# An expert-gather kernel: the dots, the scaling and the sum over a unit's slots in wide VectorE instructions

## The chip, the cores and the metric

The kernel runs on one core of a Trainium2 chip. The metric is the device time of one execution in microseconds (us). All arrays are float32 unless a shape says otherwise.

## The reference

64 batches of 256 frames pass through a tower. What matters here is the second of its blocks, a product-key layer of experts; N is 85 tokens a batch, D is 128.

```python
h = tokens(x)                                   # [64, 85, 128]
h = h + linear_attention(layernorm(h))          # block 0
# block 1, for each token q = layernorm(h)[n], H = 8 heads, K = 8:
s, idx = top_k(sub_scores, K)                   # two halves of 128 keys a head
best_s, best_pos = top_k(all 64 sums of pairs, K)
indices = ...                                   # H*K = 64 rows of 128*128
w_down, w_up = w_down_embed[indices], w_up_embed[indices]
x = einsum('nd,nhkd->nhk', q, w_down)           # the dots
vals = gelu(x) * softmax(best_s)
out = einsum('nhk,nhkd->nd', vals, w_up)        # the scaling and the sum
h = h + out
h = h + causal_linear_attention(layernorm(h))   # block 2, 8 heads of 64
h = h + two_of_eight_experts(layernorm(h))      # block 3, 128 -> 512 -> 128
```

## The kernel before

The 64 batches are one alone and 21 groups of three (NB = 3, 255 tokens). The three batches of a group are packed by DMAs into two tiles of 128 and 127 tokens, one token a partition, for block 1; so there are 43 tiles. Each tile has 64 gathered rows a token, in 4 units of UR = 16 rows (UNITS = 4). A row of the table is w_down and w_up side by side, 256 numbers.

`ring[128, 4, 16, 256]` has one place a unit. GpSimd issues an indirect DMA for each of the 64 rows of a tile: each brings one row for each of the 128 tokens. Before the gathers of unit u it waits until unit u of the tile before is summed (u_sum), and before a tile until its indices are there (t_idx, made by VectorE in t_decode, L1191).

A unit then goes through these hands. VectorE, unit_dots: 16 instructions at L1214, each multiplies a w_down row of `ring` by the token's query `qrep` (in PSUM, bank_q) and sums it into a column of `xu`; the profile shows each as a CUSTOM_DVE_ANT_0 and a short read of the accumulator. ScalarE, unit_gelu (L854): gelu of the 16 sums. VectorE, unit_share (L1220): times the softmax share, into `vu`. ScalarE, unit_scale (L860): 16 instructions, each scales a w_up row in place. TensorE, unit_sum (L533): four products with the identity, of 512 columns each, that add up four rows at a time in the bank `U`. After the tile's fourth unit VectorE's end_tile reduces U from 4 x 128 to 128 (L1225), adds the residual (L1233), and DMAs take the tile back to the layout by batch.

The order on each engine is written out by hand in a `step(s, nxt, cur, att, moe)`: step s works at once on the front end of group s+1 (nxt), the units of group s's two tiles t0 = 2s-1 and t0+1 (cur), block 2 of group s-1 (att) and block 3 of group s-2 (moe), interleaved in small pieces. Every engine runs its list strictly in order and waits by semaphores. On VectorE the eight unit_dots of a step stand between: gates and t_normalise (L1125 to L1134); t_best, t_pairs (L1161) and t_decode (L1189, L1191) of the next tile; block 2's normalise, l_queries (L1242), l_mask (L1256) and l_divide (L1268 to L1273); block 3's experts (L1366); t_share (L1197, on `es`); pool_scores (L1286, on `pw`). a_add (L1118) makes `h1`, which DMAs pack into `h1p` for t_normalise. `Chain` counts the instructions of one such list on a semaphore: `wait()` waits for all so far, `wait(1)` for all but the last.

Of the kernel before, what the change touches and what calls it, by code (L numbers as in the profile page):

```python
# [9 lines left out]
ALU = mybir.AluOpType  # L10
ACT = mybir.ActivationFunctionType
AX = mybir.AxisListType
# [4 lines left out]
N = 85  # L17
D = 128
KIN = CTX * FEAT // 2
HEADS, EXP, TOPK = 8, 128, 8  # L20
ROW = 2 * D
# [8 lines left out]
NB = 3  # L30
# [3 lines left out]
UNITS = 4  # L34
UR = HEADS * TOPK // UNITS
# [7 lines left out]
def tower(nc, xg, xl, tok_w, tok_b, wv_t, wth_t, pq_w, pq_b, pkeys, table, aq, ak, av, ao, abo,  # L43
          pool_w, pool_b, gate_w, gate_b, w1, b1, w2, b2, out, out_last):
    ctx = ExitStack()
    with ctx:
# [6 lines left out]
        def sem(name):  # L53
            return ctx.enter_context(nc.semaphore(name))
# [21 lines left out]
        ident = sb("ident", [128, 128])  # L76
# [43 lines left out]
        ring = sb("ring", [128, UNITS, UR, ROW])  # L120
# [5 lines left out]
        xu = sb("xu", [128, UR])  # L126
        th = sb("th", [128, UR])
        vu = sb("vu", [128, UNITS, UR])
# [17 lines left out]
        att = qt  # L146
# [18 lines left out]
        U = bank("bank_u")  # L165
# [3 lines left out]
        qrep = Q[:, 0:2 * D].rearrange("p (j d) -> p j d", j=2)  # L169
# [36 lines left out]
        t_es = sem("t_es")  # L206
        t_ee = sem("t_ee")
        gathered = [sem(f"gathered{u}") for u in range(UNITS)]
        u_arg = sem("u_arg")
        u_th = sem("u_th")  # L210
        u_v = sem("u_v")
# [71 lines left out]
        def first(v):  # L283
            return isinstance(v, int) and v <= 0
# [182 lines left out]
        def _(pe):  # L467
# [56 lines left out]
                    mm(S[c % 2][0:rows, :], qt_s[:, 0:rows], ck[:, cols], start=True, stop=False)  # L524
                    mm(S[c % 2][0:rows, :], ones3[:, 0:rows], cb3[:, cols], start=False, stop=True).then_inc(t_sc_ps, 1)  # L525

            def unit_sum(t, u, rows):

                pe.wait_ge(u_up, t * UNITS + (u + 1))
                if u == 0 and not first(t):  # L530
                    pe.wait_ge(t_red, t)
                for c in range(UR // 4):
                    ins = mm(U[0:rows, :], ident[0:rows, 0:rows], ring[0:rows, u, 4 * c:4 * c + 4, D:ROW],  # L533
                             start=(u == 0 and c == 0), stop=(u == UNITS - 1 and c == UR // 4 - 1))
                ins.then_inc(u_sum, 1)

            def l_turn(g, nb):
                pe.wait_ge(l_z2, g + 1)
                if not first(g):
# [174 lines left out]
            def step(s, nxt, cur, att, moe):  # L714
                t0 = s * 2 - 1
                rows = 128 if cur == NB else N

                if moe:
                    spread_gates(s - 2, moe)
                if cur == NB:  # L720
                    t_turn(t0 + 1, 128)
                    t_scores(t0 + 1, 128)
                if moe:
                    experts(s - 2, moe, 1, 2)
                if cur == NB:
                    unit_sum(t0, 0, 128)

                if moe:
                    experts(s - 2, moe, 2, 3)

                if nxt:
                    a_tokens(s + 1, nxt)
                if moe:
                    experts(s - 2, moe, 3, 4)
                if cur == NB:
                    unit_sum(t0, 1, 128)
                if att:
                    if isinstance(s, int) and s == 1:
                        pe.wait_ge(late_loaded, LATE - 16)
                    l_turn(s - 1, att)  # L740
                    l_queries(s - 1, att, (0, 1))
                if moe:
                    experts(s - 2, moe, 4, 5)

                if att:
                    l_queries(s - 1, att, (2,))
                    l_keys(s - 1, att, 0)
                if nxt:
                    a_gram_of(s + 1, nxt)
                if cur == NB:  # L750
                    unit_sum(t0, 2, 128)
                if nxt:
                    a_values(s + 1, nxt)
                    a_kv_of(s + 1, nxt)
                    a_out(s + 1, nxt)
                if att:
                    l_keys(s - 1, att, 1)
                    l_values(s - 1, att)
                    l_queries_turn(s - 1, att)

                if att:
                    l_scores(s - 1, att, 0)
                if nxt:
                    t_turn(t0 + 2, 128)
                if att:
                    l_weighted(s - 1, 0)
                if nxt:
                    t_scores(t0 + 2, 128)
                if att == NB:
                    l_scores(s - 1, att, 1)  # L770
                if cur == NB:
                    unit_sum(t0, 3, 128)
                if att == NB:
                    l_weighted(s - 1, 1)
                    l_scores(s - 1, att, 2)

                if moe:
                    experts(s - 2, moe, 5, 6)
                if att == NB:
                    l_weighted(s - 1, 2)  # L780
                if cur:
                    unit_sum(t0 + 1, 0, rows)
                if moe:
                    experts(s - 2, moe, 6, 7)

                if att:
                    l_out(s - 1, att)
                if moe:
                    experts(s - 2, moe, 7, E)
                if cur:  # L790
                    unit_sum(t0 + 1, 1, rows)

                if att:
                    l_turn_out(s - 1, att)
                if cur:
                    unit_sum(t0 + 1, 2, rows)
                if att:
                    route(s - 1, att)
                    experts(s - 1, att, 0, 1)
                if cur:  # L800
                    unit_sum(t0 + 1, 3, rows)

            run_steps(pe, step)

# [2 lines left out]
        def _(act):  # L807
# [44 lines left out]
            def unit_gelu(t, u, rows):  # L852
                act.wait_ge(u_arg, t * UNITS + (u + 1))
                act.activation(th[0:rows, :], xu[0:rows, :], ACT.Gelu_apprx_tanh).then_inc(u_th, 1)  # L854

            def unit_scale(t, u, rows):
                act.wait_ge(u_v, t * UNITS + (u + 1))
                for k in range(UR):
                    up = ring[0:rows, u, k, D:ROW]
                    ins = act.activation(up, up, ACT.Copy, scale=vu[0:rows, u, k:k + 1])  # L860
                ins.then_inc(u_up, 1)

            def l_turn(g, nb):
                n = nb * N
# [78 lines left out]
            def step(s, nxt, cur, att, moe):  # L943
# [2 lines left out]

                if cur == NB:
                    unit_gelu(t0, 0, 128)
                    unit_scale(t0, 0, 128)
                if moe:  # L950
                    spread_gates(s - 2, moe)
                if cur == NB:
# [6 lines left out]
                if moe:  # L959
                    experts(s - 2, moe, 1, 3)  # L960
                if cur == NB:
                    unit_scale(t0, 1, 128)
                    t_soft(t0 + 1, 128)
                if nxt:
                    a_rows(s + 1, nxt)
# [2 lines left out]
                    unit_gelu(t0, 2, 128)  # L968
                if moe:
                    experts(s - 2, moe, 3, 4)  # L970
                if cur == NB:
                    unit_scale(t0, 2, 128)
                if att:
                    l_turn(s - 1, att)
                if moe:
# [15 lines left out]
                    unit_gelu(t0 + 1, 0, rows)  # L991
                if att:
                    l_values(s - 1, att)
                if cur == NB:
                    unit_scale(t0, 3, 128)
                if nxt:
                    t_turn(t0 + 2, 0, 128)
                    t_scores(t0 + 2, 128)
                if cur:
                    unit_gelu(t0 + 1, 1, rows)  # L1000
                    unit_scale(t0 + 1, 0, rows)

                if moe:
                    experts(s - 2, moe, 5, 6)
# [2 lines left out]
                    l_out(s - 1, att)  # L1007
                if nxt:
                    t_keep(t0 + 2, 0, 128)
                if cur:  # L1010
                    unit_scale(t0 + 1, 1, rows)

                if cur:
                    unit_gelu(t0 + 1, 2, rows)
# [1 line left out]
                    experts(s - 2, moe, 7, E)  # L1016
                if nxt:
                    t_soft(t0 + 2, 128)
                if cur:
                    unit_scale(t0 + 1, 2, rows)  # L1020

                if att:
                    l_turn_out(s - 1, att)
# [2 lines left out]
                    unit_gelu(t0 + 1, 3, rows)  # L1026
                if att:
                    pool_soft(s - 1, att)
                if cur:
                    unit_scale(t0 + 1, 3, rows)  # L1030
                if att:
                    gate_soft(s - 1, att)
                    experts(s - 1, att, 0, 1)
# [2 lines left out]


        A_SHORT, L_SHORT = 14, 39
        A_STEPS, T_STEPS, L_STEPS, R_STEPS = 18, 76, 55, 13

        @block.vector
        def _(dve):
# [162 lines left out]

            def unit_dots(t, j, u, rows, latest=None):
                r = slice(0, rows)
                dve.wait_ge(gathered[u], t * (UR * 16) + UR * 16)
                if latest is not None:
                    dve.wait_ge(t_qrep, latest + 1)  # L1210
                dve.sem_inc(carried)
                for k in range(UR):
                    w = ring[r, u, k, 0:D]
                    ins = dve.tensor_tensor_reduce(w, w, qrep[r, j, :], 1.0, 0.0, ALU.mult, ALU.add, xu[r, k:k + 1])  # L1214
                ins.then_inc(u_arg, 1)

            def unit_share(t, j, u, rows):
                r = slice(0, rows)
                dve.wait_ge(u_th, t * UNITS + (u + 1))
                tt(vu[r, u, :], th[r], smh[r, j, u * UR:u * UR + UR], ALU.mult).then_inc(u_v, 1)  # L1220

            def end_tile(t, g, j, rows):
                r = slice(0, rows)
# [170 lines left out]
            def step(s, nxt, cur, att, moe):  # L1394
# [4 lines left out]
                    unit_dots(t0, 0, 0, 128)  # L1399
                if moe:  # L1400
                    gates(s - 2, moe)
                if cur == NB:
                    unit_share(t0, 0, 0, 128)
                if att:
                    end_tile(t0 - 1, s - 1, 1, 128 if att == NB else N)
                if cur == NB:
                    tc = t_normalise(t0 + 1, s, 1, 128)

# [36 lines left out]
                    a_add(s + 1, nxt)  # L1445
                if moe:
                    experts(s - 2, moe, 4, 5)
                if cur:
                    unit_share(t0 + 1, 1, 0, rows)
                if nxt:  # L1450
# [13 lines left out]
                    l_divide(s - 1, 1, lc)  # L1464
                if cur:
                    unit_share(t0 + 1, 1, 1, rows)
                if cur == NB:
                    end_tile(t0, s, 0, 128)
                if att == NB:
                    l_mask(s - 1, 2)  # L1470
                if nxt:
# [83 lines left out]
```

## Time and profile before

| | |
|---|---|
| median of 3 runs | 3660.34 us (3660.33 to 3662.58) |
| profiled execution | 3656.89 us, span 3655.1 us |
| busy: TensorE, VectorE, ScalarE, GpSimd | 2703.0, 2134.3, 1983.2, 2631.4 us |
| TensorE's granted clock, mean | 0.802 |
| gathers on GpSimd | 2752 |

The span runs from the first to the last instruction. Busy time is the time in which an engine ran instructions; on GpSimd it is the time of the gathers' instructions, not of the data's travel. Idle time of an engine is listed with the instruction that came next and what released it.

### The profile page before, as it was taken

The numbers are of one execution on the slowest core, as the hardware profiler recorded it, in microseconds if no ns is written. First come the engines' busy times: TensorE is split into PE (matmuls) and PEld (weight loads), VectorE is DVE, ScalarE is ACT, GpSimd is POOL, SyncE is SP. The second block draws the span as 40 slices with busy tenths as digits, with TensorE's granted clock in tenths as the row PEclk, the third lists the DMA queues.
The fourth block names the chain that finished last, engine by engine and source line by source line (L and its number), as shares of the span: only waits on it lengthen the run. The fifth ranks groups of instructions, "written<-read, shape, count | busy, mean of one in ns | idle before, by whom it ended". The sixth has DMA issues, their size and how long they took to land.

```text
span 3655.1 us, 44785 instructions
## 1 busy us (share of the span) xinstructions
PE 2703.0 (74%) x10631; PEld 1690.4 (46%) x10631; DVE 2134.3 (58%) x13273; ACT 1983.2 (54%) x5053; POOL 2631.4 (72%) x2772
## 2 busy tenths in 40 slices
PE   4455768777786877778687767778777877778688
PEld 3132545454454545445454544545454544545366
DVE  4345565565666566566656556666655666665543
ACT  1334465555556565555656555565655655555554
POOL 3777777777777777777777777777777777777740
PEclk7566788888888887787888788888877888878788
DMA  3234343444444444443434434343444444443420
GB/s 98 81 107 109 107 109 107 110 111 107 111 106 109 107 110 111 108 110 106 110 106 110 111 108 111 107 109 107 110 108 111 110 107 110 107 110 107 108 66 4
DMA packets 155446, 380.09 MB, mean 104 GB/s; under 512 B 50602, under 2 KB 66860, under 8 KB 154924
## 3 DMA queue, kind: packets, MB, share of 16 engines
q0 software_dynamic: 135168, 358.12, 37.1%
q1 hardware_dynamic: 20012, 19.10, 1.7%
q8 instruction: 85, 1.39, 0.2%
q14 instruction: 181, 1.48, 0.1%
HBM read 368.62 MB, written 2.79 MB: 102 GB/s over the span
## 4 chain that ended last, share of the span: by engine, by line
POOL 65%; issue 22%; PE 9%; DVE 2%; ACT 2%; DMA 1%; SPq 0%; POOLq 0%; DVEq 0%; ACTq 0%
POOL ring L456 65%; PE bank_u L533 1%; PE bank_x L679 1%; PE bank_x L675 1%; PE bank_s L524 1%; PE bank_l L609 1%; PE bank_l L617 1%; PE bank_l L605 1%; DVE ring L1214 1%; DMA ring<-in_table_dram,idx 1%; PE bank_l L571 0%; ACT ht L921 0%; ACT ring L860 0%; PE bank_l L584 0%; ACT vx L809 0%
## 5 line engine op out<-in xcount | busy, mean ns | idle before, releaser
L456 POOL DMA_INDIRECT ring<-in_table_dram,idx x2752 | 2628.9, 955 | 892.4 <-issue 889.3
L1214 DVE CUSTOM_DVE_ANT_0 ring<-ring,bank_q 128x128 f32<-128x128 f32 (+1 forms) x2752 | 587.7, 283 | 708.3 <-DMA ring<-in_table_dram,idx 703.4
L860 ACT ACTIVATE ring<-ring,vu 128x128 f32<-128x128 f32 (+1 forms) x2752 | 820.7, 389 | 81.3 <-DVE vu L1220 81.3
L533 PE MATMUL bank_u<-ring,ident 128*128 128x512 f32 (+1 forms) x1376 | 763.5, 706 | 104.0 <-ACT ring L860 104.0
L675 PE MATMUL bank_x<-z3t,w_s 128*128 128x255 f32 (+1 forms) x1408 | 439.8, 447 | 230.4 <-ACT ht L921 230.4
L921 ACT ACTIVATE ht<-bank_x,b_s 128x255 f32<-128x255 f32 (+1 forms) x704 | 289.3, 463 | 449.9 <-PE bank_x L675 448.0
L533 PEld LDWEIGHTS bank_u<-ring,ident 128*128 128x128 f32 (+1 forms) x1376 | 312.5, 233 | 459.2 <-issue 332.9
L675 PEld LDWEIGHTS bank_x<-z3t,w_s 128*128 128x128 f32 x1408 | 294.7, 222 | 336.0 <-ACT ht L921 253.7
L679 PE MATMUL bank_x<-ht,w_s 128*128 128x255 f32 (+1 forms) x1408 | 357.1, 399 | 23.5 <-ACT ht L921 23.5
L679 PEld LDWEIGHTS bank_x<-ht,w_s 128*128 128x128 f32 x1408 | 280.4, 205 | 78.4 <-ACT ht L921 38.0
L524 PE MATMUL bank_s<-ck,qt_s 128*128 128x512 f32 (+1 forms) x344 | 254.5, 832 | 13.4 <-ACT qt_s L809 13.4
L809 ACT ACTIVATE sc<-bank_s 128x512 f32<-128x512 f32 (+1 forms) x172 | 102.7, 597 | 233.3 <-PE bank_s L525 233.3
L1214 DVE DVE_READ_ACCUMULATOR2_ANT xu<- 128x1 f32 (+1 forms) x2752 | 227.5, 83 | 0.3
L854 ACT ACTIVATE th<-xu 128x16 f32<-128x16 f32 (+1 forms) x172 | 37.0, 215 | 339.2 <-DVE xu L1214 338.2
L571 PE MATMUL bank_l<-av_s,z2t 128*85 128x512 f32 x128 | 99.7, 905 | 141.6 <-ACT vx L809 141.0
L926 ACT ACTIVATE eo<-bank_x,b_s 128x255 f32<-128x255 f32 (+1 forms) x176 | 82.2, 467 | 159.4 <-PE bank_x L679 159.4
L854 ACT ACT_TABLE_LOAD x125 | 160.4, 1283 | 2.2
L1144 DVE MAX8 s<-sc 128x8 f32<-128x128 f32 (+1 forms) x688 | 140.8, 276 | 5.4 <-ACT sc L809 5.4
L524 PEld LDWEIGHTS bank_s<-ck,qt_s 128*128 128x128 f32 (+1 forms) x344 | 88.6, 273 | 96.5 <-issue 53.8
L921 ACT ACT_TABLE_LOAD x103 | 132.1, 1283 | 1.8
L1366 DVE SCALAR_TENSOR_TENSOR acc<-eo,gb,acc 128x85 f32<-128x85 f32 x448 | 110.9, 301 | 31.3 <-ACT eo L926 24.7
L617 PEld LDWEIGHTS bank_l<-vx,sm 85*85 85x85 f32 x1024 | 113.3, 196 | 13.5 <-issue 10.3
(197 smaller groups left out, 3531.1 us busy)
## 6 DMA issues: line engine op xcount, KB each, us to landing
ring<-in_table_dram,idx POOLq DMA_INDIRECT x2752
w_s<-in_w_dram SPq DMA_DIRECT2D x2, 2048.0 KB
x_s<-in_xg_dram SPq DMA_DIRECT2D x21, 191.2 KB, 4.2
out_dram<-acc SPq DMA_DIRECT2D x21, 127.5 KB
h1p<-h SPq DMA_DIRECT2D x43, 42.5 KB
h<-h2p SPq DMA_DIRECT2D x43, 42.5 KB
ring<-in_pq_w_dram SPq DMA_DIRECT2D x1, 512.0 KB, 3.5
ring<-in_pkeys_dram SPq DMA_DIRECT2D x1, 512.0 KB, 4.2
```

Of the source, the lines that this page charges most:

```text
L456: pool.indirect_dma_start(ring[0:rows, u, k, :], None, table, bass.IndirectOffsetOnAxis(ap=idx[0:rows, j, c:c + 1], axis=0)).then_inc(gath ...
L524: mm(S[c % 2][0:rows, :], qt_s[:, 0:rows], ck[:, cols], start=True, stop=False)
L533: ins = mm(U[0:rows, :], ident[0:rows, 0:rows], ring[0:rows, u, 4 * c:4 * c + 4, D:ROW], start=(u == 0 and c == 0), stop=(u == UNITS - 1 a ...
L617: ins = mm(G[odd][0:N, m * (LD + 1):(m + 1) * (LD + 1)], sm[:, odd, m, :], vx[:, b, 2 * m + odd, :], start=True, stop=True)
L675: ins = mm(X[i % 2][:, m * n:m * n + n], w1_s[:, e, k * D:(k + 1) * D], x, start=True, stop=True)
L679: ins = mm(X[i % 2][:, 0:n], w2_s[:, e, m, :], ht[:, e % 2, m, 0:n], start=(m == 0), stop=(m == HB - 1))
L854: act.activation(th[0:rows, :], xu[0:rows, :], ACT.Gelu_apprx_tanh).then_inc(u_th, 1)
L860: ins = act.activation(up, up, ACT.Copy, scale=vu[0:rows, u, k:k + 1])
L921: ins = act.activation(ht[:, e % 2, k, 0:n], X[i % 2][:, m * n:m * n + n], ACT.Gelu, bias=b1_s[:, e, k:k + 1])
L1144: ch.did(dve.max(s8[r, i, :], sc[r, i, :]))
L1214: ins = dve.tensor_tensor_reduce(w, w, qrep[r, j, :], 1.0, 0.0, ALU.mult, ALU.add, xu[r, k:k + 1])
L1366: ins = stt(acc[:, b, :], eo[:, e % EO, b, :], gb[:, b, e:e + 1], before[:, b, :], ALU.mult, ALU.add)
```

## The change

TensorE's unit_sum and ScalarE's unit_scale are removed with all their calls. VectorE's unit_dots becomes two products of 8 rows (128 x 1024) with the query repeated, in place, and two reductions into `xu`, with the Chain u_dve between them. VectorE's unit_share goes on, after `vu`, with one product of all 16 w_up rows with `vu` repeated (128 x 2048, in place) and one reduction over the 16 rows, read with a stride, into the unit's own 128 columns of `U`. So U holds a partial sum for each unit in place of one for each row modulo four, and end_tile reduces it as before. end_tile of the tile before moves ahead of unit_share(t0, 0), and end_tile of tile t0 moves from after unit_share(t0+1, 1) to before unit_share(t0+1, 0). The semaphores u_v, u_up and u_sum stay, and are now raised by VectorE.

```diff
@@ -524,16 +525,6 @@
                     mm(S[c % 2][0:rows, :], qt_s[:, 0:rows], ck[:, cols], start=True, stop=False)
                     mm(S[c % 2][0:rows, :], ones3[:, 0:rows], cb3[:, cols], start=False, stop=True).then_inc(t_sc_ps, 1)
 
-            def unit_sum(t, u, rows):
-
-                pe.wait_ge(u_up, t * UNITS + (u + 1))
-                if u == 0 and not first(t):
-                    pe.wait_ge(t_red, t)
-                for c in range(UR // 4):
-                    ins = mm(U[0:rows, :], ident[0:rows, 0:rows], ring[0:rows, u, 4 * c:4 * c + 4, D:ROW],
-                             start=(u == 0 and c == 0), stop=(u == UNITS - 1 and c == UR // 4 - 1))
-                ins.then_inc(u_sum, 1)
-
             def l_turn(g, nb):
                 pe.wait_ge(l_z2, g + 1)
                 if not first(g):
...
-                if cur == NB:
-                    unit_sum(t0, 0, 128)
...
@@ -852,13 +827,6 @@
             def unit_gelu(t, u, rows):
                 act.wait_ge(u_arg, t * UNITS + (u + 1))
                 act.activation(th[0:rows, :], xu[0:rows, :], ACT.Gelu_apprx_tanh).then_inc(u_th, 1)
-
-            def unit_scale(t, u, rows):
-                act.wait_ge(u_v, t * UNITS + (u + 1))
-                for k in range(UR):
-                    up = ring[0:rows, u, k, D:ROW]
-                    ins = act.activation(up, up, ACT.Copy, scale=vu[0:rows, u, k:k + 1])
-                ins.then_inc(u_up, 1)
 
             def l_turn(g, nb):
                 n = nb * N
...
                 if cur == NB:
                     unit_gelu(t0, 0, 128)
-                    unit_scale(t0, 0, 128)
...
-        A_STEPS, T_STEPS, L_STEPS, R_STEPS = 18, 76, 55, 13
+        A_STEPS, T_STEPS, U_STEPS, L_STEPS, R_STEPS = 18, 76, 3, 55, 13
...
@@ -1205,19 +1160,33 @@
 
             def unit_dots(t, j, u, rows, latest=None):
                 r = slice(0, rows)
+                ch = Chain(dve, u_dve, t * UNITS + u, U_STEPS)
                 dve.wait_ge(gathered[u], t * (UR * 16) + UR * 16)
                 if latest is not None:
                     dve.wait_ge(t_qrep, latest + 1)
-                dve.sem_inc(carried)
-                for k in range(UR):
-                    w = ring[r, u, k, 0:D]
-                    ins = dve.tensor_tensor_reduce(w, w, qrep[r, j, :], 1.0, 0.0, ALU.mult, ALU.add, xu[r, k:k + 1])
-                ins.then_inc(u_arg, 1)
+                half = UR // 2
+                for i in range(2):
+                    w = ring[r, u, i * half:i * half + half, 0:D]
+                    ch.did(tt(w, w, qrep[r, j, :].unsqueeze(1).to_broadcast([rows, half, D]), ALU.mult))
+                for i in range(2):
+                    ch.wait(1)
+                    sums = dve.tensor_reduce(xu[r, i * half:i * half + half], ring[r, u, i * half:i * half + half, 0:D],
+                                             AX.X, ALU.add)
+                    if i == 0:
+                        ch.did(sums)
+                    else:
+                        sums.then_inc(u_arg, 1)
+                ch.end()
 
             def unit_share(t, j, u, rows):
                 r = slice(0, rows)
                 dve.wait_ge(u_th, t * UNITS + (u + 1))
                 tt(vu[r, u, :], th[r], smh[r, j, u * UR:u * UR + UR], ALU.mult).then_inc(u_v, 1)
+                dve.wait_ge(u_v, t * UNITS + (u + 1))
+                up = ring[r, u, :, D:ROW]
+                tt(up, up, vu[r, u, :].unsqueeze(2).to_broadcast([rows, UR, D]), ALU.mult).then_inc(u_up, 1)
+                dve.wait_ge(u_up, t * UNITS + (u + 1))
+                dve.tensor_reduce(U[r, u * D:u * D + D], up.rearrange("p k d -> p d k"), AX.X, ALU.add).then_inc(u_sum, 1)
 
             def end_tile(t, g, j, rows):
                 r = slice(0, rows)
@@ -1399,10 +1368,10 @@
                     unit_dots(t0, 0, 0, 128)
                 if moe:
                     gates(s - 2, moe)
+                if att:
+                    end_tile(t0 - 1, s - 1, 1, 128 if att == NB else N)
                 if cur == NB:
                     unit_share(t0, 0, 0, 128)
-                if att:
-                    end_tile(t0 - 1, s - 1, 1, 128 if att == NB else N)
                 if cur == NB:
                     tc = t_normalise(t0 + 1, s, 1, 128)
 
@@ -1445,6 +1414,8 @@
                     a_add(s + 1, nxt)
                 if moe:
                     experts(s - 2, moe, 4, 5)
+                if cur == NB:
+                    end_tile(t0, s, 0, 128)
                 if cur:
                     unit_share(t0 + 1, 1, 0, rows)
                 if nxt:
@@ -1464,8 +1435,6 @@
                     l_divide(s - 1, 1, lc)
                 if cur:
                     unit_share(t0 + 1, 1, 1, rows)
-                if cur == NB:
-                    end_tile(t0, s, 0, 128)
                 if att == NB:
                     l_mask(s - 1, 2)
                 if nxt:
```

## Rows read from the trace of the kernel before

**Rows 1.** The page, busy us, share and instructions of each engine.

```profile
PE 2703.0 (74%) x10631; PEld 1690.4 (46%) x10631; DVE 2134.3 (58%) x13273; ACT 1983.2 (54%) x5053; POOL 2631.4 (72%) x2772
```

**Rows 2.** Groups on GpSimd: operands, count, busy us, mean ns, idle us before, releasers.

```profile
L456 POOL DMA_INDIRECT ring<-in_table_dram,idx x2752 | 2628.9, 955 | 892.4 <-issue 889.3 <-PE bank_u L533 3.0
```

**Rows 3.** Timeline of GpSimd: start us, us, instruction, idle us before.

```profile
57.79 1.30 POOL L456 DMA_INDIRECT ring<-in_table_dram,idx  x1 [54.40 <-issue]
...
1014.47 0.95 POOL L456 DMA_INDIRECT ring<-in_table_dram,idx  x1 [0.30 <-issue]
...
3523.76 0.94 POOL L456 DMA_INDIRECT ring<-in_table_dram,idx  x1 [0.30 <-issue]
```

**Rows 4.** Groups of VectorE, ScalarE and TensorE, whole span.

```profile
L1214 DVE CUSTOM_DVE_ANT_0 ring<-ring,bank_q 128x128 f32<-128x128 f32 (+1 forms) x2752 | 587.7, 283 | 708.3 <-DMA ring<-in_table_dram,idx 703.4 <-DVE smh L1201 4.1 <-issue 0.4
...
L1189 DVE TENSOR_REDUCE iab<-hit 128x128 f32<-128x1024 f32 (+1 forms) x43 | 52.5, 1220 | 1.5
...
L1161 DVE TENSOR_TENSOR pair<-s 128x512 f32<-128x512 f32 (+1 forms) x43 | 29.9, 695 | 0.8
L1225 DVE TENSOR_REDUCE usum<-bank_u 128x128 f32<-128x512 f32 (+1 forms) x43 | 29.2, 678 | 6.1 <-PE bank_u L533 6.1
...
L860 ACT ACTIVATE ring<-ring,vu 128x128 f32<-128x128 f32 (+1 forms) x2752 | 820.7, 389 | 81.3 <-DVE vu L1220 81.3
...
L533 PE MATMUL bank_u<-ring,ident 128*128 128x512 f32 (+1 forms) x1376 | 763.5, 706 | 104.0 <-ACT ring L860 104.0
```

**Rows 5.** VectorE by stretch: us, busy us, then clock, DMA share, GB/s.

```profile
1073.70:1098.40 24.70, 23.16 (x137) 1.00 0.41 103
...
sum 162.50, DVE 98.31; mean DVE 12.29
```

**Rows 6.** Waits of VectorE in that step: us, times, longest us.

```profile
DVE ring L1214 <- DMA ring<-in_table_dram,idx: 28.7, 6, 14.6
DVE pw L1286 <- PE bank_l L651: 6.0, 1, 6.0
DVE den L1197 <- ACT es L850: 5.7, 1, 5.7
DVE st L1125 <- DMA h1p<-h: 5.1, 1, 5.1
DVE mx L1242 <- PE bank_l L553: 3.7, 1, 3.7
```

**Rows 7.** Timeline of GpSimd and VectorE around three pair products.

```profile
200.92 0.95 POOL L456 DMA_INDIRECT ring<-in_table_dram,idx  x1 [0.30 <-issue]
...
201.53 0.69 DVE L1161 TENSOR_TENSOR pair<-s 128x512 f32<-128x512 f32 x1
...
1005.06 0.69 DVE L1161 TENSOR_TENSOR pair<-s 128x512 f32<-128x512 f32 x1
...
1005.13 1.45 POOL L456 DMA_INDIRECT ring<-in_table_dram,idx  x1 [0.30 <-issue]
...
2056.08 1.17 POOL L456 DMA_INDIRECT ring<-in_table_dram,idx  x1 [0.30 <-issue]
...
2056.40 0.68 DVE L1161 TENSOR_TENSOR pair<-s 128x512 f32<-128x512 f32 x1
```

**Rows 8.** Timeline around a reduction, and around products with an input in PSUM.

```profile
1011.24 1.22 DVE L1189 TENSOR_REDUCE iab<-hit 128x128 f32<-128x1024 f32 x1
...
1011.97 0.95 POOL L456 DMA_INDIRECT ring<-in_table_dram,idx  x1 [0.30 <-issue]
...
1084.48 0.95 POOL L456 DMA_INDIRECT ring<-in_table_dram,idx  x1 [0.30 <-issue]
...
1084.87 0.92 DVE L1256 TENSOR_TENSOR sm<-bank_l,causal 85x340 f32<-85x340 f32 x2
```

**Rows 9.** Timeline: a tile's indices ready, and its first gather.

```profile
1098.19 0.23 DVE L1191 SCALAR_TENSOR_TENSOR idx<-iab 128x64 uint32<-128x64 f32 x1
...
1112.81 0.94 POOL L456 DMA_INDIRECT ring<-in_table_dram,idx  x1 [0.30 <-issue]
```

More of the change, by code:

```diff
@@ L208, in tower @@
         gathered = [sem(f"gathered{u}") for u in range(UNITS)]
+        u_dve = sem("u_dve")
         u_arg = sem("u_arg")
@@ L734, in step @@
                     experts(s - 2, moe, 3, 4)
-                if cur == NB:
-                    unit_sum(t0, 1, 128)
                 if att:
@@ L749, in step @@
                     a_gram_of(s + 1, nxt)
-                if cur == NB:
-                    unit_sum(t0, 2, 128)
                 if nxt:
@@ L770, in step @@
                     l_scores(s - 1, att, 1)
-                if cur == NB:
-                    unit_sum(t0, 3, 128)
                 if att == NB:
@@ L780, in step @@
                     l_weighted(s - 1, 2)
-                if cur:
-                    unit_sum(t0 + 1, 0, rows)
                 if moe:
@@ L789, in step @@
                     experts(s - 2, moe, 7, E)
-                if cur:
-                    unit_sum(t0 + 1, 1, rows)
                 if att:
                     l_turn_out(s - 1, att)
-                if cur:
-                    unit_sum(t0 + 1, 2, rows)
                 if att:
@@ L799, in step @@
                     experts(s - 1, att, 0, 1)
-                if cur:
-                    unit_sum(t0 + 1, 3, rows)
             run_steps(pe, step)
@@ L961, in step @@
                 if cur == NB:
-                    unit_scale(t0, 1, 128)
                     t_soft(t0 + 1, 128)
@@ L970, in step @@
                     experts(s - 2, moe, 3, 4)
-                if cur == NB:
-                    unit_scale(t0, 2, 128)
                 if att:
@@ L993, in step @@
                     l_values(s - 1, att)
-                if cur == NB:
-                    unit_scale(t0, 3, 128)
                 if nxt:
@@ L1000, in step @@
                     unit_gelu(t0 + 1, 1, rows)
-                    unit_scale(t0 + 1, 0, rows)
                 if moe:
@@ L1010, in step @@
                 if cur:
-                    unit_scale(t0 + 1, 1, rows)
-                if cur:
                     unit_gelu(t0 + 1, 2, rows)
@@ L1018, in step @@
                     t_soft(t0 + 2, 128)
-                if cur:
-                    unit_scale(t0 + 1, 2, rows)
                 if att:
@@ L1028, in step @@
                     pool_soft(s - 1, att)
-                if cur:
-                    unit_scale(t0 + 1, 3, rows)
                 if att:
@@ L1466, in step @@
                     unit_share(t0 + 1, 1, 1, rows)
-                if cur == NB:
-                    end_tile(t0, s, 0, 128)
                 if att == NB:
```

## The prediction

> **What bounds the kernel now.** I read the page's busy shares first. TensorE and GpSimd stand at 74% and 72%, VectorE at 58%, ScalarE at 54% [rows 1]. No engine looks full, so the share alone decides nothing.
>
> The GpSimd group of the gathers settles it [rows 2]. Its 2752 gathers are busy 2628.9 us at 955 ns each. Of the 892.4 us idle ahead of them only 3.0 us has a releaser (TensorE's sum of a unit). The rest is "issue", time in which the engine waited for nothing that the profile shows. The timeline tells what that is: a gather takes 0.95 us, then 0.30 us pass, then the next begins, so they start every 1.25 us [rows 3]. The first starts at 57.8 us and the last ends at 3523.76 + 0.94 = 3524.7 us. GpSimd is thus saturated for 3466.9 us, 95% of the span, and 130 us of tail follow. Whatever lengthens a gather lengthens the kernel. What is taken from TensorE or ScalarE in that stretch gains nothing.
>
> A step (two tiles, 128 gathers) costs GpSimd 128 x 1.251 = 160 us. VectorE stays behind it with room: it waited 703.4 us for gathered rows [rows 4].
>
> **The change, part by part.** A unit is 16 gathered rows; there are 43 x 4 = 172.
>
> *Removed.* ScalarE's scaling, 820.7 / 172 = 4.77 us a unit, and TensorE's identity products, 763.5 / 172 = 4.44 us a unit [rows 4]. Both are off the bound, so I give them nothing directly. What they do is shorten waits of VectorE (below).
>
> *The dots.* They take 587.7 / 172 = 3.42 us a unit now. The new ones are two products and two reductions of 128x1024. The trace has a reduction of exactly that size at 1220 ns [rows 4]. A product of 128x512 takes 695 ns [rows 4], which by (1220 - 695) / 512 = 1.025 ns an element makes 1220 ns for 1024 too. Neighbours overlap by about 0.07 us when one does not wait for the other (the L1214 operations show 283 ns each against a pace of 214), so 4 x 1.22 - 3 x 0.07 = 4.67 us: +1.25 us on VectorE. The products' second operand is qrep in PSUM, as it is now.
>
> *The scaling and the sum.* One product of 128x2048, `ring` by `vu`, both in SBUF, and one reduction of 128x2048. By the same slope, 1.22 + 1024 x 1.025 ns = 2.27; I take 2.29. With two waits on itself that is 4.65 us more, or 5.9 us a unit with the dots, 47 us a step.
>
> *Does VectorE still keep up?* In one step (974.2 to 1136.7) it is busy 98.3 of 162.5 us and waits 28.7 us for gathered rows [rows 5, 6]. The other 133.8 us would become 181 us. But its other waits of that step shrink. The 5.1 us for the packed `h1p` [rows 6] pass while the new 4.65 us run, since unit_share stands between a_add and t_normalise. The same holds for 5.7 us on `es`, which besides come behind a 4.77 us scaling on ScalarE that goes. `pw` (6.0) and `mx` (3.7) hang on copies of ScalarE queued behind a scaling; I expect some 5 and 3.7 back, and 1 of the small ones. That is 20 us: 161 us a step, an estimate. The densest part is between dots(t1,1) and dots(t1,2), 24.7 us with 23.2 busy [rows 5]. It becomes some 29 us, and the next two parts catch up. The indices are ready at 1098.4 us against a gather at 1112.8, 14 us of room [rows 9], of which the change uses 5 to 8.
>
> *The product and the gathers.* This is the term that counts. The pair product L1161 also has two SBUF tensors as inputs, is of the same operation, and takes 0.69 us. At 1005.06 it covers a gather's start: that gather takes 1.45 us in place of 0.95 and ends 0.82 us after the product's end (1005.75 to 1006.58) [rows 7]. At 2056.40 it begins 0.32 us into a gather, which takes 1.17 and ends 0.17 us after the product [rows 7]. Read backwards from 0.946, a gather has two points, at about 0.13 and 0.78 us, at which it stands still until the product is done. A product that fits between two points does nothing: the one at 201.53 begins 0.61 us into a gather and ends after it at 202.22, and the gather takes 0.95 [rows 7]. A reduction of 1.22 us over a gather's first half leaves it at 0.95, and so do products with one input in PSUM over its later point [rows 8]. So the new dots and the new reduction cost GpSimd nothing, and the 2.29 us product costs it dearly. The points are 0.65 and 0.60 us apart, so a product of 2.29 us always covers one. It adds 2.29 less the time from its start to the next point. With starts spread evenly, that wait is (0.65² + 0.60²) / (2 x 1.25) = 0.31 us: 1.98 us a unit. The bounds are 2.29 - 0.65 = 1.64 and 2.29. Of the 172, the last unit's comes after the last gather: 171 x 1.98 = 339 us, between 280 and 392. The step becomes 160 + 8 x 1.98 = 176 us for GpSimd, against 161 for VectorE.
>
> The Trainium skill (SBUF — State Buffer, "SBUF: two separate sides") calls the pair of ports that VectorE and GpSimd share an exclusive lock, held for a whole instruction, but its box on starved gathers names only operations in a 2-port mode, and VectorE: DVE Perf Modes ("The perf-mode tier table") gives an fp32 tensor_tensor no such mode. By that box alone the product would cost the gathers nothing and the sum would stay near 3660. GPSIMD Engine Reference ("Key points") adds instructions with two SBUF inputs, and the trace agrees with that page: 1.45 against 0.95 us.
>
> *Moves.* end_tile goes ahead of unit_share, so that U is read before it is rewritten, and in the step's middle from after share(t1,1) to before share(t1,0), because VectorE itself now ends the sum. It is 1 us of work, with nothing queued that is late. No DMA is added.
>
> *The tail.* The last unit loses 4.77 + 4.44 us of ScalarE and TensorE and gets 4.65 us on VectorE, but pool_rows and gates of two groups now queue behind those. I take +1 us, between -5 and +5.
>
> *Sum.* The profiled execution took 3656.9 us (span 3655.1); 3656.9 + 339 + 1 = 3997. The median of the runs is 3.4 us above it: 4000 us.
>
> **Rivals.**
>
> *VectorE becomes the bound on top.* If none of its 20 us of waits shrinks, it needs 181 us a step against 176: 21.5 x 5 = 108 us more, 4108. For it: TensorE and ScalarE wait for VectorE in turn, so a late VectorE makes its own waits. Against: those engines lose 35 and 38 us of work a step. It decides from 15 us of waits that stay.
>
> *The reduction over rows is slow.* It reads elements 1 KB apart in SBUF. The one of L1225, 512 elements at 678 ns [rows 4], also reads with a stride and keeps pace, but from PSUM. At half pace it takes 2.1 us more a unit, 161 + 17 = 178 a step: +2 x 21.5 = 45, 4045.
>
> *The product does not stop the gathers* (the other side). `vu` has 16 values a row, repeated; if its port were let go after those, or blocking ended with the first part of a long product, GpSimd keeps 160 us a step. VectorE at 161 would then run level with it: 3660 to 3690, no slower if ten more us of its waits go. It decides where blocking is under 0.04 us a unit (7 us in all). Against: `pair` has repeated operands too, and blocks to its end [rows 7].
>
> *The engines relieved give time back.* Only in head and tail could they; 5 us at most.
>
> **How the numbers follow.** My forecast, GpSimd lengthened and still the bound, 0.72 (3940 to 4053). VectorE the bound on top, 0.13. The slow reduction, 0.05. No blocking, 0.07, of which 0.03 within 0.2%. Something else, 0.03. Leaving out no blocking and the far end of the second gives 3925 to 4105. A measurement of this kernel can tell 0.2% (7 us) from no change. Faster 0.01, same 0.03, slower 0.96.
>
> **What would show it.** Right: the gathers' mean goes from 955 ns to some 1080 with the pauses of 0.30 us kept, no wait of GpSimd for VectorE's sums or indices, single gathers of 2.6 to 3.2 us, each over a product of 2.29 us; reductions of the same length with gathers of 0.95; VectorE near 3130 us busy (80 to 85%), its wait for gathered rows down from 703 to some 300; TensorE near 1940 busy and ScalarE near 1160. Wrong: gathers of 0.95 us throughout; or waits of GpSimd for L1191 or for the new reduction, and none of VectorE for gathered rows. The forecast also falls if products start at one and the same point of a gather, which moves the sum inside its bounds.

## The result, and the profile after

The changed kernel takes 3927.98 us (median of 8 runs, 3922.85 to 3932.02) against 3661.46 us: a ratio of 1.0725, 95% interval 1.0713 to 1.0737. 4000 was forecast, with a range of 3925 to 4105. The direction, the bound and its mechanism were right; the size came out at four fifths. The result is only 3 us inside the range, and below the band of 3940 to 4053 that had the chance of 0.72.

The page of the changed kernel, busy us, share and instructions of each engine:

```profile
PE 2102.0 (54%) x9255; PEld 1424.8 (36%) x9255; DVE 3327.7 (85%) x8801; ACT 1184.0 (30%) x2301; POOL 2898.6 (74%) x2772
```

Beside [rows 1], TensorE lost 601 us, ScalarE 799, and VectorE gained 1193. One could read "VectorE is now the bound at 85%". GpSimd's group says otherwise (groups, whole span, columns as in [rows 2]):

```profile
L457 POOL DMA_INDIRECT ring<-in_table_dram,idx x2752 | 2896.2, 1052 | 892.7 <-issue 892.4
```

The gathers take 1052 ns in place of 955, 267.3 us in all, and the idle time ahead of them is the same 892 us, nearly all of it "issue". But for 0.3 us GpSimd never waits for VectorE's sums or indices. The span grew by 272.2 us: 267.3 in the gathers, 4.6 in the tail (last gather to end, 135.0 us against 130.4), 0.3 ahead of the first gather.

VectorE's groups, whole span, of the change's own lines:

```profile
L1189 DVE TENSOR_REDUCE bank_u<-ring 128x128 f32<-128x2048 f32 (+1 forms) x172 | 623.2, 3623 | 5.9
L1170 DVE TENSOR_TENSOR ring<-ring,bank_q 128x1024 f32<-128x1024 f32 (+1 forms) x344 | 403.9, 1215 | 226.2 <-DMA ring<-in_table_dram,idx 224.5
...
L1187 DVE TENSOR_TENSOR ring<-ring,vu 128x2048 f32<-128x2048 f32 (+1 forms) x172 | 395.1, 2297 | 5.9
```

Three of the four durations are those forecast, with the reductions of the dots (L1173) at 1210 ns. The last reduction takes 3.62 us in place of 2.29. Still VectorE waits 224.5 us for gathered rows (703.4 in [rows 4]), so it keeps ahead of GpSimd.

The timeline of GpSimd and VectorE around two products by `vu` (start us, us):

```profile
682.88 2.34 DVE L1187 TENSOR_TENSOR ring<-ring,vu 128x2048 f32<-128x2048 f32 x1
...
682.90 0.94 POOL L457 DMA_INDIRECT ring<-in_table_dram,idx  x1 [0.30 <-issue]
...
1046.76 0.94 POOL L457 DMA_INDIRECT ring<-in_table_dram,idx  x1 [0.30 <-issue]
...
1047.21 2.29 DVE L1187 TENSOR_TENSOR ring<-ring,vu 128x2048 f32<-128x2048 f32 x1
1048.01 2.31 POOL L457 DMA_INDIRECT ring<-in_table_dram,idx  x1 [0.30 <-issue]
1049.53 3.59 DVE L1189 TENSOR_REDUCE bank_u<-ring 128x128 f32<-128x2048 f32 x1
1050.62 0.95 POOL L457 DMA_INDIRECT ring<-in_table_dram,idx  x1 [0.30 <-issue]
```

The second product ends at 1049.50, the gather that began under it 0.82 us later, at 1050.32, as the pair product at 1005.06 of [rows 7] had it. The gather already under way at 1046.76 is not held, though the product lies over its second half: it takes 0.94. The reduction, 3.59 us long, holds nothing. At 682.90 the gather begins 0.02 us after the product and is not held either; the product takes 2.34 us in place of 2.29.

The whole trace says the same. Leave out the first three products, which lie over gathers of the first tile, and the last, which comes after all gathers. Each of the other 168 holds exactly one gather: the first that begins 0.05 us or more after the product's start. That gather ends 0.82 us after the product. In 17 cases a gather begins 0.02 to 0.04 us after the product's start; it goes free, and the next is held. In 112 cases a gather was under way when the product began; it took 0.94 to 1.06 us and ended long before the product.

### The profile page after: what moved, and what is told of

It is laid out like the page before. It is cut to its first block, busy times and chain, and to the rows that moved or that the text cites. A ratio compares the mean times of both kernels' runs of the same rounds, so it can differ in the third digit from the quotient of the medians.

```text
span 3927.3 us, 34658 instructions
## 1 busy us (share of the span) xinstructions
PE 2102.0 (54%) x9255; PEld 1424.8 (36%) x9255; DVE 3327.7 (85%) x8801; ACT 1184.0 (30%) x2301; POOL 2898.6 (74%) x2772
## 4 chain that ended last, share of the span: by engine, by line
POOL 73%; issue 22%; PE 3%; DVE 2%; ACT 0%; DMA 0%; POOLq 0%; SPq 0%; DVEq 0%; ACTq 0%
POOL ring L457 73%; PE bank_x L670 1%; PE bank_x L666 1%; ACT ht L889 0%; PE bank_l L608 0%; DMA ring<-in_table_dram,idx 0%; DVE i L1104 0%; DVE s L1099 0%; PE bank_l L600 0%; DVE ring L1170 0%; DVE ring L1187 0%; DVE hit L1141 0%; DMA wth_s<-in_wth_t_dram 0%; PE bank_s L525 0%; DVE bank_u L1189 0%
## 5 line engine op out<-in xcount | busy, mean ns | idle before, releaser
L457 POOL DMA_INDIRECT ring<-in_table_dram,idx x2752 | 2896.2, 1052 | 892.7 <-issue 892.4
L666 PE MATMUL bank_x<-z3t,w_s 128*128 128x255 f32 (+1 forms) x1408 | 464.4, 470 | 448.7 <-ACT ht L889 448.7
L1189 DVE TENSOR_REDUCE bank_u<-ring 128x128 f32<-128x2048 f32 (+1 forms) x172 | 623.2, 3623 | 5.9
L1170 DVE TENSOR_TENSOR ring<-ring,bank_q 128x1024 f32<-128x1024 f32 (+1 forms) x344 | 403.9, 1215 | 226.2 <-DMA ring<-in_table_dram,idx 224.5
L666 PEld LDWEIGHTS bank_x<-z3t,w_s 128*128 128x128 f32 x1408 | 313.6, 238 | 552.7 <-ACT ht L889 471.7
L1173 DVE TENSOR_REDUCE xu<-ring 128x8 f32<-128x1024 f32 (+1 forms) x344 | 402.1, 1210 | 0.0
L1187 DVE TENSOR_TENSOR ring<-ring,vu 128x2048 f32<-128x2048 f32 (+1 forms) x172 | 395.1, 2297 | 5.9
L670 PE MATMUL bank_x<-ht,w_s 128*128 128x255 f32 (+1 forms) x1408 | 382.8, 421 | 26.8 <-ACT ht L889 26.8
L645 PE MATMUL bank_l<-pw,ones 1*128 1x255 f32 (+1 forms) x44 | 25.5, 682 | 271.7 <-DVE pw L1269 271.7
L600 PE MATMUL bank_l<-qt,kt 64*85 64x85 f32 x1024 | 112.5, 314 | 69.4 <-DVE qe L1242 69.4
L608 PE MATMUL bank_l<-vx,sm 85*85 85x65 f32 x1024 | 123.2, 291 | 28.5 <-DVE sm L1225 27.9
```

Source lines behind the costliest of these rows:

```text
L457: pool.indirect_dma_start(ring[0:rows, u, k, :], None, table, bass.IndirectOffsetOnAxis(ap=idx[0:rows, j, c:c + 1], axis=0)).then_inc(gath ...
L608: ins = mm(G[odd][0:N, m * (LD + 1):(m + 1) * (LD + 1)], sm[:, odd, m, :], vx[:, b, 2 * m + odd, :], start=True, stop=True)
L666: ins = mm(X[i % 2][:, m * n:m * n + n], w1_s[:, e, k * D:(k + 1) * D], x, start=True, stop=True)
L670: ins = mm(X[i % 2][:, 0:n], w2_s[:, e, m, :], ht[:, e % 2, m, 0:n], start=(m == 0), stop=(m == HB - 1))
L1170: ch.did(tt(w, w, qrep[r, j, :].unsqueeze(1).to_broadcast([rows, half, D]), ALU.mult))
L1173: sums = dve.tensor_reduce(xu[r, i * half:i * half + half], ring[r, u, i * half:i * half + half, 0:D], AX.X, ALU.add)
```

## The experiments

Every kernel ran beside the kernel before; ratios are to it, with their 95% intervals. "Held" is the growth of the gathers' sum over 2628.9 us [rows 2].

**vu in PSUM** (p1). The product's second tensor moves, nothing else.

```diff
-        vu = sb("vu", [128, UNITS, UR])
+        vu = Q[:, 2 * D:2 * D + UNITS * UR].rearrange("p (u k) -> p u k", u=UNITS)
```

> The changed kernel with vu in PSUM, so that the 128x2048 product has one SBUF tensor input in place of two; all its instructions and their sizes stay. Theory G (the product with two SBUF inputs holds the gathers up): the gathers' mean goes from 1052 back to about 955 ns, none over 1.5 us beside a product; GpSimd then needs 160 us a step and VectorE some 163 (its time less its waits for gathered rows), so the kernel ends at 3680 to 3740. Rival V (VectorE's load sets the time whatever the gathers do): 3928 stays, with gathers of 955 ns and pauses of GpSimd for sums or indices.

3823.65 us, 1.0449 (1.0428 to 1.0470). GpSimd's group:

```profile
L457 POOL DMA_INDIRECT ring<-in_table_dram,idx x2752 | 2633.3, 957 | 1042.6 <-issue 898.2 <-DVE idx L1146 144.0 <-DVE bank_u L1189 0.3
```

The hold is gone: 957 ns. But the time fell by 104 us, not by the 263 us that are no longer held, because a second limit stands right behind. GpSimd now waits 144.0 us for indices (L1146), a wait that the changed kernel had at 0.3 us. Theory G was right on the hold and wrong on the number; of rival V only the pauses for indices came, and 3928 did not stay.

**The product in four** (p2): `ring` by `vu` in four products of 128x512, both still in SBUF.

```diff
-                tt(up, up, vu[r, u, :].unsqueeze(2).to_broadcast([rows, UR, D]), ALU.mult).then_inc(u_up, 1)
+                for k in range(0, UR, 4):
+                    ins = tt(ring[r, u, k:k + 4, D:ROW], ring[r, u, k:k + 4, D:ROW],
+                             vu[r, u, k:k + 4].unsqueeze(2).to_broadcast([rows, 4, D]), ALU.mult)
+                ins.then_inc(u_up, 1)
```

> The changed kernel with the 128x2048 product cut into four of 128x512 (0.69 us each, one every 0.62). Theory G1 (what is held is let go between products): a gather waits only to the end of the product in which it starts, 0.3 us on average, two gathers a unit: 0.7 us a unit in place of 1.56, and 3790 to 3830. Theory G2 (it stays held while products follow each other): the four act as one of 2.56 us, 1.8 us a unit, 3970. Rival V: 0.27 us more of VectorE a unit, 3975 whatever the gathers show.

3842.46 us, 1.0493 (1.0473 to 1.0512). GpSimd's group, and the timeline around one run of four:

```profile
L457 POOL DMA_INDIRECT ring<-in_table_dram,idx x2752 | 2664.7, 968 | 1034.8 <-issue 899.9 <-DVE idx L1146 134.9
```

```profile
1091.67 2.50 DVE L1188 TENSOR_TENSOR ring<-ring,vu 128x512 f32<-128x512 f32 x4
1092.68 1.10 POOL L457 DMA_INDIRECT ring<-in_table_dram,idx  x1 [0.30 <-issue]
...
1094.08 0.95 POOL L457 DMA_INDIRECT ring<-in_table_dram,idx  x1 [0.30 <-issue]
```

The same multiplications hold 36 us in place of 267. A gather waits to the end of the product it begins under (1.10 us) and goes on before the next: G1, and G2 falls. It is less than G1's 0.7 us a unit, 0.21, since a unit mostly holds one gather and not two. A gather that is let go begins the next one 0.82 + 0.30 = 1.12 us after a product's end, and by then the product that runs has only 0.09 us left, as at 1094.08. The rest of the time is again the wait for indices, 134.9 us.

**The query in SBUF** (p3): the dots' two products get a second SBUF input.

```diff
-        qrep = Q[:, 0:2 * D].rearrange("p (j d) -> p j d", j=2)
+        qrep = sb("qrep", [128, 2, D])
```

> The changed kernel with the repeated query qrep in SBUF in place of PSUM: the two 128x1024 products of the dots get two SBUF inputs; durations stay. Theory G: they now hold the gathers up as the long product does. By G2, as one stretch of 2.37 us, 1.7 us a unit more: 4220; by G1, to the end of each, about 1.1 us a unit more: 4115. Rival (only the product with vu does that, by its repeated inner values): 3928.

3982.92 us, 1.0878 (1.0858 to 1.0898); the gathers sum up to 2949.1 us at 1072 ns, 53 us more than in the changed kernel, and no wait for indices. So the dots hold too, and the rival that only `vu` does falls. The size was missed by far: 0.31 us a unit, and that is a net figure. By the trace the gathers beside the dots' products are 94 us longer, 0.56 us for each of 168 units; but the products by `vu` now begin at other points of a gather and hold 218 us in place of 256 in these units. In 145 of the 168 pairs the held gather goes on at the end of the first product, as here, where it ends at 969.37. The second product passes in the 1.12 us until the next gather begins, so it holds nothing:

```profile
968.15 2.36 DVE L1170 TENSOR_TENSOR ring<-ring,qrep 128x1024 f32<-128x1024 f32 x2 [2.69 <-DMA ring<-in_table_dram,idx]
...
969.13 1.05 POOL L457 DMA_INDIRECT ring<-in_table_dram,idx  x1 [0.30 <-issue]
```

In the other 23, of which 21 come directly behind the product of L1213, the gather is held to the end of the second: the one at 950.83 takes 3.29 us. So G1 does not hold everywhere, and why these differ is open.

**Reading neighbours** (p4): the last reduction reads 16 neighbours of a row. It adds up the wrong elements; the sum over rows is left out.

```diff
-dve.tensor_reduce(U[r, u * D:u * D + D], up.rearrange("p k d -> p d k"), AX.X, ALU.add)
+dve.tensor_reduce(U[r, u * D:u * D + D].rearrange("p (k a) -> p k a", k=UR), up.rearrange("p k (a b) -> p k a b", b=UR), AX.X, ALU.add)
```

> The changed kernel with the last reduction reading 16 neighbours of a row in place of one element from each of the 16 rows (it adds up the wrong elements: the sum over rows is left out, only the reading order is tried). Same size, 2048 to 128. If the 3.62 us come from the stride of 1 KB, it takes 2.29 us, VectorE loses 229 us of busy time and waits that much longer for gathered rows. Theory G: the time stays 3928 within 10 us, since GpSimd is the bound. Rival V: up to 229 us less, 3700.

3920.56 us, 1.0710 (1.0691 to 1.0730). VectorE's groups:

```profile
L1170 DVE TENSOR_TENSOR ring<-ring,bank_q 128x1024 f32<-128x1024 f32 (+1 forms) x344 | 404.0, 1215 | 425.4 <-DMA ring<-in_table_dram,idx 424.6 <-DVE smh L1156 0.2
...
L1189 DVE TENSOR_REDUCE bank_u<-ring 128x128 f32<-128x2048 f32 (+1 forms) x172 | 394.7, 2295 | 5.9
```

The stride costs 1.33 us a unit, 229 us of VectorE. Taking them away moved the time by 7 us, and the two intervals overlap (1.0713 to 1.0737 and 1.0691 to 1.0730); VectorE's wait for gathered rows took the rest (424.6 us). In the changed kernel VectorE's load is not the bound.

**One part alone** (m1, m2): the kernel before, with ScalarE's scalings replaced by the one product, dots and TensorE's sum as before. m2 also has vu in PSUM.

```diff
+                dve.wait_ge(u_v, t * UNITS + (u + 1))
+                up = ring[r, u, :, D:ROW]
+                tt(up, up, vu[r, u, :].unsqueeze(2).to_broadcast([rows, UR, D]), ALU.mult).then_inc(u_up, 1)
```

> The kernel before with one part of the change alone: the 128x2048 product by vu (both in SBUF) in place of ScalarE's 16 scalings. The dots stay 16 instructions, TensorE keeps the sum. VectorE is busy some 2134 + 395 = 2530 us, 65%, so it cannot be the bound. Theory G (a product with two SBUF inputs that covers a gather's start holds it to its end): gathers of 1050 us on the mean in place of 955 (in ns), 1.56 us a unit, and 3660 + 267 = 3925. Rival V (the changed kernel's time comes from VectorE's 85%): 3660.

> The same with vu in PSUM. Theory G: gathers back to 955 ns, GpSimd the bound as before, and ScalarE's 821 us gone for nothing: 3650 to 3665. Rival V: the same number; the pair of runs tells, not this one alone. If the product itself were what costs, wherever vu lies, it would stay at 3925.

m1: 3899.36 us, 1.0655 (1.0639 to 1.0671). m2: 3663.84 us, 1.0010 (1.0001 to 1.0020). GpSimd's group of m1, then of m2:

```profile
L456 POOL DMA_INDIRECT ring<-in_table_dram,idx x2752 | 2872.4, 1044 | 892.5 <-issue 890.7 <-PE bank_u L533 1.5 <-DVE idx L1171 0.3
```

```profile
L456 POOL DMA_INDIRECT ring<-in_table_dram,idx x2752 | 2634.0, 957 | 892.5 <-issue 889.1 <-PE bank_u L533 3.0 <-DVE idx L1171 0.3
```

This pair settles the cause: a second input in SBUF, and not the product itself or VectorE's load. The product alone, on a VectorE busy 64% of the span and waiting 982.5 us for rows, holds the gathers by 244 us, beside 267 in the changed kernel; with its small operand in PSUM 5 us are left. ScalarE's 794 us less bought nothing either.

**By column** (p5): vu in PSUM, the product written so that the reduction reads neighbours, with the right sums.

```diff
+                turned = ring[r, u, :, 0:D].rearrange("p a (b k) -> p a b k", k=UR)
+                tt(turned.rearrange("p a b k -> p k a b"), up.rearrange("p k (a b) -> p k a b", a=UR),
+                   vu[r, u, :].unsqueeze(2).unsqueeze(3).to_broadcast([rows, UR, UR, D // UR]), ALU.mult).then_inc(u_up, 1)
```

> The changed kernel with vu in PSUM, and the product written by column into the unit's w_down halves, whose dots are done, so that the last reduction reads 16 neighbours. Theory now: with vu in PSUM the gathers are free and what is left of 3824 over 3660 is VectorE's load, 87% busy, as GpSimd's waits for indices show (144 us). The reduction at 2.29 in place of 3.62 us takes 229 us from VectorE, if the product's strided writes cost nothing: no waits of GpSimd, 3655 to 3690. Rival: the stride costs the product what the reduction gains, 3820 stays.

3824.80 us, 1.0450 (1.0435 to 1.0464): no better than p1. VectorE's groups:

```profile
L1188 DVE TENSOR_TENSOR ring<-ring,bank_q 128x2048 f32<-128x2048 f32 (+1 forms) x172 | 620.7, 3609 | 5.9
```

The reduction (L1191) takes 2294 ns now. The stride moved from the reads of the reduction to the writes of the product and cost the same there, as the rival had it.

**Both** (p6): p1 and p4 together; the sum over rows is left out.

> The changed kernel with both: vu in PSUM, and the last reduction reading 16 neighbours (it adds up the wrong elements; the sum over rows is left out). If 3824 with vu in PSUM is VectorE's load, 229 us less of it bring VectorE from 168 to 158 us a step, under GpSimd's 160: no more waits of GpSimd for indices, 3660 to 3680. If those waits come from the order of VectorE's work or from latencies, and not from its load, most of the 163 us stay.

3662.47 us, 0.9995 (0.9984 to 1.0006). GpSimd's group:

```profile
L457 POOL DMA_INDIRECT ring<-in_table_dram,idx x2752 | 2630.3, 956 | 891.8 <-issue 891.8
```

The waits for indices are gone, VectorE waits 163.6 us for rows. So what p1 had left, 161 us, was VectorE's load, and the 229 us that the stride costs were enough to remove it.

**Sixteen products** (m3): m1 with the product in 16 of 128x128.

```diff
+                for k in range(UR):
+                    up = ring[r, u, k, D:ROW]
+                    ins = tt(up, up, vu[r, u, k:k + 1].to_broadcast([rows, D]), ALU.mult)
+                ins.then_inc(u_up, 1)
```

> The kernel before with ScalarE's scalings replaced by 16 VectorE products of 128x128 a unit, ring by vu, both in SBUF: 3.4 us in place of one of 2.29. G1 (a gather's start waits only to the end of the product it falls into): at most 0.2 us a gather, some 0.2 to 0.3 us a unit, 3695 to 3710, though VectorE spends more time in products with two SBUF inputs than with the one long one (3899). If time in such products were what counts, it would be over 4000.

3778.83 us, 1.0311 (1.0287 to 1.0335), 119 us held, 0.7 us a unit: over what G1 gives, and far from the 4000 of the rival. Two places of the timeline:

```profile
935.37 3.40 DVE L1204 TENSOR_TENSOR ring<-ring,vu 128x128 f32<-128x128 f32 x16
...
936.38 0.95 POOL L456 DMA_INDIRECT ring<-in_table_dram,idx  x1 [0.30 <-issue]
...
1347.48 3.33 DVE L1204 TENSOR_TENSOR ring<-ring,vu 128x128 f32<-128x128 f32 x16
...
1349.30 2.33 POOL L456 DMA_INDIRECT ring<-in_table_dram,idx  x1 [0.30 <-issue]
```

The first run lets its gathers through. The second holds one to its end (1350.81 + 0.82), as one long product would. Both kinds are common: of 168 runs, 85 hold a gather to their end, and the gathers under them are 113 us longer in all; in the other 83 it is 0.4 us, but there the run of products takes 3.41 us (median) in place of 3.32. Products of 128 start every 0.20 us and last 0.29, so they overlap; those of 512 overlap too, by 0.08 of 0.69 us, and none of p2's runs held a gather to its end. What decides between the two outcomes is open.

**The first tile with 128 rows** (b1): the kernel before, away from the change.

```diff
+            pool.memset(idx[:], 0).then_inc(consts, 1)
...
-            gather(0, 1, N, True)
+            gather(0, 1, 128, True)
```

> The kernel before with the first tile's 64 gathers fetching 128 rows in place of 85 (indices of the spare rows are zero). They take 1104 ns with 85 partitions against 946 with 128. If that is the price of an odd number of partitions, 64 x 0.16 = 10 us go: 3650. Rival: more rows cost more or the same, 3660.

3649.77 us, 0.9962 (0.9947 to 0.9976), faster than both kernels. The gathers sum up to 2617.2 us, 11.7 less than in [rows 2]. Whether it is the odd number of partitions that costs is not shown, since only 85 and 128 were tried. A gather of its first tile:

```profile
58.26 0.95 POOL L457 DMA_INDIRECT ring<-in_table_dram,idx  x1 [0.30 <-issue]
```

## Why the prediction was right, and where it was not

*The bound.* Right: GpSimd's gathers before and after, with pauses of 0.30 us kept. TensorE's and ScalarE's relief bought nothing (m2).

*The product holds the gathers.* Right, shown by m1 against m2 (244 us held against 5, 236 us of time) and p1. The term was mis-sized: 1.98 us a unit was forecast, with 1.64 and 280 us in all as the lower bounds; 267.3 / 171 = 1.56 and 267 us were measured, below both. So the range was met by luck, through a lower end that was not worked out from this term. The step that failed is the second point, at 0.78 us into a gather, taken from the pair product at 2056.40 of [rows 7]. In the changed kernel 79 of the products by `vu` lie over it, like the one at 1047.21, and none holds a gather there. The prediction could have seen it: in [rows 7] it read the product at 201.53 as one that fits between two points, but that product runs from 0.61 to 1.30 us into its gather, over the point at 0.78, and the gather takes 0.95.

With the start as the only point, the sum comes out. A held gather had 0.13 us of its own work done before it stood still, and it begins 0.05 to 1.30 us behind the product, 0.67 on average if evenly spread: 2.30 - 0.13 - 0.67 = 1.50 us. The trace has 0.65 on average and 1.52 us, 256 us for the 168 products and 4 for the first three; the other 8 of the 267 us lie on gathers that no product by `vu` held. Why pair products like the one at 2056.40, directly behind L1273, did hold a gather in its second half is open. The single gathers took 1.89 to 3.06 us where 2.6 to 3.2 was forecast.

The Trainium skill (GPSIMD Engine Reference, "Key points") had instructions with two SBUF inputs contend with GpSimd, and SBUF — State Buffer ("SBUF: two separate sides") a lock that the one who starts first keeps for a whole instruction; beside operations in a 2-port mode it names VectorE's with two SBUF inputs, against a GpSimd operation that reads SBUF, which the prediction passed over when it read only the narrower box. p1 agrees with Key points, 957 against 1052 ns, and so does m2. For one long product the trace agrees with the lock, but not for all that was run. Where a product came over a gather under way, it took its 2.29 us all the same, 109 times (2286 to 2294 ns); and in m3 and in 23 pairs of p3 a gather was held over several instructions. The narrower box, of 2-port modes alone, would have given 3660.

*The reductions and products with PSUM cost GpSimd nothing.* Right: in m2 and p6 the gathers take 957 and 956 ns.

*VectorE's new work.* The dots came out as forecast (1.21 to 1.22 us each). The reduction over rows was the rival: 3.62 us, so VectorE is busy 3328 us and not 3130. The rival priced it at 45 us; under the hold taking it away gained some 7, within the noise (p4), without the hold 161 (p1 against p6).

*VectorE's waits shrink by 20 us a step.* Right. Its idle time apart from that for gathered rows went from 3655.1 - 2134.3 - 703.4 = 817 to 3927.3 - 3327.7 - 224.5 = 375 us, 20.6 us in each of 21.5 steps. The four waits that were named, for `h1p`, `es`, `pw` and `mx`, make 360 us of it: they went from 105.6 + 88.4 + 123.0 + 79.3 to 0.7 + 0 + 3.2 + 32.4.

*No blocking: 3660 to 3690.* Wrong as priced: p1 made that case, and it gives 3824, because the strided reduction was not in it: without the stride (p6) it is 3662.

*The tail.* 4.6 us more, against 1 forecast with 5 as the bound. No run takes it apart.

*TensorE.* It is busy 2102 us and not near 1940, since the products that stay take longer (L666 below). It is not the bound, so the time does not show it.

## What to carry to other kernels

When GpSimd issues the gathers and they run back to back, price a VectorE instruction first by where its operands lie: a long product of two SBUF tensors stops the next gather until it ends, and putting the small operand in PSUM took 244 us held to 5 here. Look for the second limit before counting on such a gain: p1 freed 263 us of hold and only 104 of time, since VectorE's load came next. Relieving an engine is worth nothing where the engine that bounds never waits for it: m2 took 794 us from ScalarE and gained nothing. And where an operand can't be moved, cut the product: four of 128x512 held 36 us in place of 267.

## What the hardware showed that was not expected

A reduction of 128x2048 to 128x128 takes 2295 ns when it reads neighbours and 3623 ns when it reads one element every 1 KB of SBUF; a product of 128x2048 takes 2287 ns with dense writes and 3609 ns with writes 64 bytes apart. A gather to 85 partitions takes 1104 ns of GpSimd, to 128 partitions 946 ns. TensorE's granted clock, a mean over the span, was 0.689 in the changed kernel, where TensorE is 54% busy, and 0.802 before, at 74%; its products at L666 took 470 ns in place of 447. While the gathers run, nothing of the time hangs on it, since GpSimd doesn't wait for TensorE. In the tail the clock was 0.82 in place of 0.89, and how much of the 4.6 us there comes from it is not shown.
